# Fourth feed-forward of a gated eight-sublayer block: the gates of the first 512 tokens made apart from the rest, with four buffers for the turned gates

## What was changed

The last part of the gate chain (ranks, the best four, the scaling to sum one) becomes `best_four`, run for the first four token tiles ahead of the step loop, and for the other twelve within step 0, behind the low hidden parts of step 1 and ahead of the first scaling. gT gets a buffer for each group of 512 tokens; a copy into it no longer waits for a write-out. TensorE turns groups 1 to 3 in steps 2 to 4 instead of 1 to 3, and VectorE copies them at the end of steps 1 to 3. GpSimd clears the old semaphores after the weights of two experts instead of first.

```diff
--- before.py
+++ after.py
@@ -2026,7 +2026,7 @@
         pr = sb("pr", [P, NT, E])
         m1 = sb("m1", [P, NT])
         gates = sb("gates", [P, NT, E])
-        gT = sb("gT", [E, CT])
+        gT = sb("gT", [E, NC, CT])
         cmp1, cmp2 = (sums[:, 2 * i:2 * i + 2, :].rearrange("p s n -> p (s n)").rearrange("p (t e f) -> p t e f", e=E, f=E)
                       for i in range(2))
         rank = sb("rank", [P, NT, E])
@@ -2044,7 +2044,7 @@
                 def gate_rows(q):
                     sp.wait_ge(gT_copied, q + 1)
                     sp.dma_start(c.gate_rows[:, q * CT:(q + 1) * CT],
-                                 gT[:]).then_inc(rows_out, 16)
+                                 gT[:, q, :]).then_inc(rows_out, 16)
                     sp.wait_ge(rows_out, 16 * (q + 1))
 
                 def load_gates(q):
@@ -2099,8 +2099,7 @@
                         pe.matmul(Y, w2l[:, part], high, start=False, stop=(f == FT - 1)).then_inc(used, 1)
 
                 def turn_gates(q):
-                    if q == 0:
-                        pe.wait_ge(gates_ready, 1)
+                    pe.wait_ge(gates_ready, 1 if q == 0 else 2)
                     need(pe, gT_copied, q)
                     for t in range(CH):
                         m = pe.transpose(GB[0:E, t * P:(t + 1) * P], gates[:, CH * q + t, :], c.ident[:])
@@ -2123,8 +2122,10 @@
                     q, e = K[k]
                     if k + 1 < len(K):
                         up(k + 1)
-                    if k < NC:
-                        turn_gates(k)
+                    if k == 0:
+                        turn_gates(0)
+                    if 2 <= k <= NC:
+                        turn_gates(k - 1)
                     down(k)
                     if e == 1 and q >= 1:
                         turn_sum(q - 1)
@@ -2157,7 +2158,6 @@
 
             @block.gpsimd
             def _(g):
-                c.clear_spent(g)
                 for s, all_loads in w["loaded"]:
                     g.wait_ge(s, all_loads)
 
@@ -2171,6 +2171,8 @@
                     if e == 0:
                         low(0)
                     g.tensor_copy(w2h[:, cols(e)], w["W2"][:, cols(e)]).then_inc(w2h_ready, 1)
+                    if e == 1:
+                        c.clear_spent(g)
                 low(1)
                 for k in range(len(K)):
                     q, e = K[k]
@@ -2241,33 +2243,55 @@
                 chain(v.tensor_reduce(m1[:], pr[:], AX.X, ALU.add))
                 chain(v.reciprocal(m1[:], m1[:]))
                 chain(v.tensor_tensor(pr[:], pr[:], b8(m1[:]), ALU.mult))
-                v.tensor_tensor(cmp1, other(pr[:]), mine(pr[:]), ALU.is_gt)
-                chain(v.tensor_tensor(cmp2, other(pr[:]), mine(pr[:]), ALU.is_equal))
-                chain(v.tensor_tensor(cmp2.rearrange("p t e f -> p t (e f)"),
-                                      cmp2.rearrange("p t e f -> p t (e f)"),
-                                      w["before"].rearrange("p (a n) -> p a n", a=1).broadcast_to([P, NT, E * E]), ALU.mult))
-                chain(v.tensor_tensor(cmp1, cmp1, cmp2, ALU.add))
-                chain(v.tensor_reduce(rank[:], cmp1, AX.X, ALU.add))
-                chain(v.tensor_single_scalar(rank[:], rank[:], 4.0, ALU.is_lt))
-                chain(v.tensor_tensor(pr[:], pr[:], rank[:], ALU.mult))
-                chain(v.tensor_reduce(m1[:], pr[:], AX.X, ALU.add))
-                chain(v.reciprocal(m1[:], m1[:]))
-                chain(v.tensor_tensor(pr[:], pr[:], b8(m1[:]), ALU.mult))
-                v.tensor_scalar(gates[:], pr[:], tgate, None, ALU.mult).then_inc(gates_ready, 1)
+
+                def best_four(T, part):
+                    n = T.stop - T.start
+                    p = pr[:, T, :]
+                    c1, c2 = cmp1[:, 0:n], cmp2[:, 0:n]
+                    theirs = p.rearrange("p t (a e) -> p t a e", a=1).broadcast_to([P, n, E, E])
+                    ours = p.rearrange("p t (e a) -> p t e a", a=1).broadcast_to([P, n, E, E])
+                    per_token = m1[:, T].rearrange("p (t a) -> p t a", a=1).broadcast_to([P, n, E])
+                    if part == 0:
+                        v.tensor_tensor(c1, theirs, ours, ALU.is_gt)
+                        chain(v.tensor_tensor(c2, theirs, ours, ALU.is_equal))
+                    elif part == 1:
+                        chain(v.tensor_tensor(c2.rearrange("p t e f -> p t (e f)"), c2.rearrange("p t e f -> p t (e f)"),
+                                              w["before"].rearrange("p (a n) -> p a n", a=1).broadcast_to([P, n, E * E]),
+                                              ALU.mult))
+                        chain(v.tensor_tensor(c1, c1, c2, ALU.add))
+                    elif part == 2:
+                        chain(v.tensor_reduce(rank[:, T, :], c1, AX.X, ALU.add))
+                        chain(v.tensor_single_scalar(rank[:, T, :], rank[:, T, :], 4.0, ALU.is_lt))
+                        chain(v.tensor_tensor(p, p, rank[:, T, :], ALU.mult))
+                    else:
+                        chain(v.tensor_reduce(m1[:, T], p, AX.X, ALU.add))
+                        chain(v.reciprocal(m1[:, T], m1[:, T]))
+                        chain(v.tensor_tensor(p, p, per_token, ALU.mult))
+                        v.tensor_scalar(gates[:, T, :], p, tgate, None, ALU.mult).then_inc(gates_ready, 1)
+
+                def place_gates(q):
+                    v.wait_ge(gT_ready, q + 1)
+                    v.tensor_copy(gT[:, q, :], GB[0:E, :]).then_inc(gT_copied, 1)
+
+                for part in range(4):
+                    best_four(slice(0, CH), part)
                 hidden_low(0)
                 for k in range(len(K)):
                     q, e = K[k]
-                    if k < NC:
-                        v.wait_ge(gT_ready, k + 1)
-                        need(v, rows_out, 16 * k)
-                        v.tensor_copy(gT[:], GB[0:E, :]).then_inc(gT_copied, 1)
+                    if k == 0:
+                        place_gates(0)
                     if q == 0 and e + 1 < E:
                         w2_low(e + 1)
                     if q == 0 and e + 2 < E:
                         w1_low(e + 2)
                     if k + 1 < len(K):
                         hidden_low(k + 1)
+                    if k == 0:
+                        for part in range(4):
+                            best_four(slice(CH, NT), part)
                     scale(k)
+                    if 1 <= k < NC:
+                        place_gates(k)
                     if e == 1 and q >= 1:
                         add_x(q - 1)
                 add_x(NC - 1)
```

## The computation

```python
def _L3_ffn_ref(x, router_w, up_w, down_w):
    H = 512
    E = 8
    K = 4
    router_logits = jnp.einsum('bsd,de->bse', x, router_w)
    routing_weights = jax.nn.softmax(router_logits, axis=-1)
    topk_weights, topk_indices = jax.lax.top_k(routing_weights, K)
    topk_weights = topk_weights / jnp.sum(topk_weights, axis=-1, keepdims=True)
    h = jnp.einsum('bsd,edh->bseh', x, up_w)
    h = jax.nn.gelu(h)
    expert_outputs = jnp.einsum('bseh,ehd->bsed', h, down_w)
    gathered = jnp.take_along_axis(expert_outputs, topk_indices[:, :, :, None], axis=2)
    output = jnp.sum(topk_weights[:, :, :, None] * gathered, axis=2)
    return output
...
x = x + jnp.tanh(g_ffn[3]) * _L3_ffn_ref(_layernorm(x, axis=-1), L3_ffn_router_w, L3_ffn_up_w, L3_ffn_down_w)
```

## The kernel as it stood

| | before |
|---|---|
| median of 3 runs | 1521.91 us |
| lowest to highest | 1521.24 to 1523.77 us |
| profiled execution, its own time | 1519.31 us |
| its span | 1517.6 us |
| TensorE busy | 1276.3 us (84%) |
| VectorE busy | 1013.7 us (67%) |
| ScalarE busy | 784.2 us (52%) |
| GpSimd busy | 589.1 us (39%) |

### Profiler output for the unedited kernel

One profiled execution on the slowest core, in us unless ns is written; L12 is line 12 of the kernel. 1 busy time (PEld: TensorE's weight loads), 2 busy tenths in 40 slices (PEclk: granted clock), 3 DMA queues, 4 the chain that ended last, 5 costly groups with the idle time before them and its releaser, 6 DMA issues. The chain is left out here.

```text
span 1517.6 us, 29026 instructions
## 1 busy us (share of the span) xinstructions
PE 1276.3 (84%) x9236; PEld 1043.7 (69%) x9236; DVE 1013.7 (67%) x3165; ACT 784.2 (52%) x1905; POOL 589.1 (39%) x985
## 2 busy tenths in 40 slices
PE   3899878996699999999685888862957899689998
PEld 2677655896588888888583666642946777468887
DVE  5788544355587777778466778752336888577776
ACT  1456543200687777777430545551312556358886
POOL 6477710001344444444354001123235778612222
PEclk9999979898799999999895999985976999789999
DMA  3753020000900000000004652201226642042120
GB/s 70 109 71 57 11 70 1 1 2 11 256 21 5 2 5 5 1 2 2 1 1 59 103 89 43 41 10 28 41 55 107 110 73 30 1 76 65 46 53 14
DMA packets 68198, 66.22 MB, mean 44 GB/s; under 512 B 8769, under 2 KB 55874, under 8 KB 68050
## 3 DMA queue, kind: packets, MB, share of 16 engines
q1 hardware_dynamic: 66290, 60.76, 21.3%
q0 software_dynamic: 1760, 3.61, 1.3%
HBM read 31.36 MB, written 12.58 MB: 29 GB/s over the span
## 5 line engine op out<-in xcount | busy, mean ns | idle before, releaser
L2812 POOL TENSOR_SCALAR L_pn<-L_pn,L_rs 128x256 f32<-128x256 f32 x128 | 138.7, 1084 | 191.1 <-DVE L_rs L2834 188.4
L483 ACT ACTIVATE L_pt<-bank 128x384 f32<-128x384 f32 x256 | 122.4, 492 | 73.8 <-PE bank L353 72.4
L587 POOL TENSOR_SCALAR_AFFINE_SELECT L_pt<-L_pt 128x254 f32<-128x254 f32 x256 | 105.3, 411 | 79.3 <-ACT L_pt L483 77.6
L342 PE MATMUL bank<-L_k_stack,L_q_stack 128*128 128x192 f32 x512 | 124.5, 333 | 8.5 <-DVE L_mx L652 8.5
L2768 ACT ACTIVATE L_pn<-bank,L_nm 128x256 f32<-128x256 f32 x256 | 119.6, 474 | 23.2 <-DVE L_nm L2857 23.2
L2210 DVE TENSOR_TENSOR F_hl<-F_hs,F_hh 128x512 fp32r<-128x512 f32 x128 | 102.2, 824 | 36.0 <-ACT F_hh L2147 35.9
L593 POOL TENSOR_SCALAR_AFFINE_SELECT L_pt<-L_pt 128x254 f32<-128x254 f32 x256 | 105.2, 411 | 0.0
L1257 DVE TENSOR_REDUCE L_mx<-bank 128x2 f32<-128x512 f32 x128 | 85.1, 680 | 29.4 <-PE bank L954 28.8
L353 PE MATMUL bank<-L_q_stack,L_k_stack 128*128 128x192 f32 x512 | 101.0, 283 | 4.2 <-DMA L_q_stack<-L_sh 4.0
L342 PEld LDWEIGHTS bank<-L_k_stack,L_q_stack 128*128 128x128 f32 x512 | 92.5, 211 | 14.0 <-DVE L_mx L652 11.8
L2857 DVE TENSOR_REDUCE L_nm<-bank 128x2 f32<-128x512 f32 x128 | 87.6, 685 | 19.0 <-PE bank L2644 18.0
(11 more groups left out here) (463 smaller groups left out, 3688.0 us busy)
## 6 DMA issues: line engine op xcount, KB each, us to landing
L_q_stack<-L_parts SPq DMA_DIRECT2D x144, 64.0 KB
L_k_stack<-L_parts SPq DMA_DIRECT2D x144, 64.0 KB
expert_rows<-zrow SPq DMA_DIRECT2D x8, 1024.0 KB, 9.8
F_gb<-gate_rows SPq DMA_DIRECT2D x32, 256.0 KB, 4.0
L_ct<-in_ctxT SPq DMA_DIRECT2D x32, 128.0 KB, 4.9
place_middle<-in_F_W SPq DMA_DIRECT2D x16, 256.0 KB, 5.4
place_last<-in_F_W SPq DMA_DIRECT2D x16, 256.0 KB, 4.9
place_first<-in_F_W SPq DMA_DIRECT2D x9, 256.0 KB
```

Of the source, the lines that this page charges most:

```text
L342: m = pe.matmul(NPS[n % 2][:, t * W:(t + 1) * W], QS[:, r, h, t * P:(t + 1) * P], KS[:, r, h, lo[t]:lo[t] + W], start=not masked, stop=Tru ...
L483: act.activation(pt[:, n % PR, :, :], src, ACT.Exp, scale=scale).then_inc(p_ready, 1)
L587: g.affine_select(out=far, in_=far, compare_op=ALU.is_ge, fill=0.0, base=-1, pattern=[[WINDOW, TPB], [-1, P - 1]], channel_multiplier=1).t ...
L2812: g.tensor_scalar(pn[:, n % 4, 0, :], pn[:, n % 4, 0, :], rs[:, n % 4, 0:1], None, ALU.mult).then_inc(norm0_ready, 1)
```

## Measured

New time over old: 0.9937, so faster.

| | before | after |
|---|---|---|
| median | 1522.51 us (4 runs) | 1512.51 us (4 runs) |
| lowest to highest | 1521.24 to 1523.77 us | 1510.42 to 1516.07 us |
| profiled execution, its own time | 1519.31 us | 1516.07 us |
| its span | 1517.6 us | 1514.3 us |
| stage of the change: first logit matmul to end of span | 1517.6 - 1308.25 = 209.4 us | 1514.3 - 1312.29 = 202.0 us |

The ratio is 0.9937, 95% interval 0.9916 to 0.9958: the kernel became 6.4 to 12.8 us faster, 9.6 at the centre. The two profiled executions differ by less, because the stage of the change starts 4 us later in the second one, behind sublayers whose code is the same.

A forecast was written before the change was run, and what follows sets the result against it. The prediction took TensorE, held up twice by VectorE, as the engine to watch at the start of the fourth feed-forward. It summed -5.0 - 2.5 - 4.5 - 1.0 + 6.0 = -7 us to 1515 us, range 1511 to 1519.

The forecast's parts named there:

- The first 5.0 us wait and its slow clock go: Start of the fourth feed-forward: TensorE no longer waits 5.0 us for all tokens' gates, nor loses 2.5 us to slow clock.
- this wait, as 5 to 6 us: TensorE waits for low parts of W1 behind the moved three quarters of the chain: 5 to 6 us, +6.0 in the sum.
- first wait against new wait: TensorE at the fourth feed-forward: -5.0 and -2.5 us for the gates, against +6.0 us for low parts of W1.
- Four buffers remove the 4.5 us: TensorE's 4.5 us wait for W1's low part, behind VectorE's third copy of turned gates, goes with four buffers: -4.5 us.
- the slow clock behind the second wait: Slow TensorE clock after the 4.5 us wait for W1's low part: replaced by slow clock behind the moved chain, no own term.
- The forecast length of the moved work: VectorE: three quarters of the gate chain, about 7.8 us, ahead of the first scaling and low parts of W1.
- 3.5 to 4.5: VectorE's gate chain for the first quarter of the tokens: some 3.5 to 4.5 us, with fixed costs and GpSimd beside it.
- "1 us" for the later clearing of semaphores: Start of the fourth feed-forward: weight splits come earlier, so the logits are copied before 1317.01 us; 1 us gained.

## Review

### Why the total was right, and which of its parts were not

The prediction was 1515 us, 7 us less than the 1521.91 then known, with 1511 to 1519 as range; the median came out at 1512.51, and the stage of the change 7.3 us shorter. The main cause is that the wait for the write-out of the turned gates is gone. In the kernel before, VectorE idled 6.31 us ahead of its third copy of turned gates, and the low part of W1 that TensorE needed stood behind that copy. Four buffers alone, put into the kernel before, shortened the stage from 209.4 to 202.5 us, 6.9 of the 7.3. The later copies that come with the split remove the same wait once more. The split itself only exchanged one wait of TensorE for another.

- "The first 5.0 us wait and its slow clock go" was right as an event: the first down product starts 6.6 us earlier in the stage, and the clock was 1.00 in the seven microseconds around it. As a gain it was not: three quarters of the best-four work moved ahead of the low part of W1 for expert 3, and TensorE waits 4.9 us there. With the best-four work of those 1536 tokens left out of the changed kernel, the stage fell by 6.4 us more, wait and slow clock together. The prediction had foreseen this wait, as 5 to 6 us, and put 6.0 into its sum.
- The split, first wait against new wait, was forecast as -7.5 + 6.0 = -1.5 us. With everything else of the change in place, the chain whole and the copies at their old places, the stage took 200.7 us against 202.0: split and later copies together show +1.3 us, at the edge of what one trace tells, and no gain.
- "Four buffers remove the 4.5 us" was mis-sized: they gave 6.9 us. The sum had set the slow clock behind the second wait against the one behind the new wait and counted neither; in the first trace of the kernel before it was 0.76 over 1353 to 1360 us, or 7 x 0.24 = 1.7 us, and behind the new wait again 0.76 over seven microseconds. Put where they arise, the same terms are -4.5 - 1.7 = -6.2 us for the buffers and -7.5 + 6.0 + 1.7 = +0.2 for the split, each within about 1 us of what was measured.
- The forecast length of the moved work, 7.8 us, was three quarters of the 10.4 us of the whole chain. It took 6.4 us, and the first quarter took 5.4 us, not 3.5 to 4.5.
- The prediction missed that the change removes the wait for the write-out twice. With one buffer put back into the changed kernel, no copy waited for a write-out, the stage took 202.8 us, and the kernel 1513.78 us, ratio 0.9934 against 0.9937. There the second write-out was issued at 1349.2 us, 10.2 us after the last of the eight spread loads, and stands behind none of them. So the buffers are enough without the split, and the split with its later copies, beside the later clearing, is enough without the buffers; whether the later copies would do without the split was not tried.
- "1 us" for the later clearing of semaphores was too low. With the clearing back in front the stage was 2.5 us longer; added to the buffers alone it took off 1.8 us (202.5 to 200.7). GpSimd's first cast comes 4.0 us earlier in the stage, and the copy of the logits 1.74 us.
- Added one after the other in this order, the parts are -6.9 (buffers), -1.8 (clearing) and +1.3 (split and later copies). In another order they differ: taken out of the whole change, the buffers were worth 0.8 us and the clearing 2.5. The prediction had -4.5, -1.0 and -1.5. That its sum met the stage so closely was in part luck: the gains of the buffers and of the clearing were too small by 2.4 and 0.8 us, and that of the split too large by 2.8.
- The median fell 9.6 us (6.4 to 12.8), the stage 6.6 to 8.6 by two traces of the kernel before, one of the changed kernel and one of the changed kernel with one buffer. The code ahead of the stage is the same; in eight traces the stage began anywhere from 1306.2 to 1312.3 us. Whether the 1 to 3 us between the two are more than this spread stays open.

### What to carry to other kernels

When an engine waits for a buffer to be written out, ask what else stands behind that wait in its order, and what the write-out is queued behind: here a 16 KB write-out cost TensorE 4.5 us through a copy that had nothing to do with the product that waited. Before splitting a chain, look at what stands behind the place where the moved part lands; here it was put ahead of weights that the next product needed, and the wait came back at 4.9 us. (A place behind those weights was not tried.) A change made of several parts should be measured part by part, since a total that fits says little about them, and in both orders, since two parts can remove the same wait.

### What the runs showed of the hardware

- A small write-out queued behind large loads waits for them. In the kernel before, the second write-out was issued from 1342.1 to 1343.5 us and the copy that waited for it started at 1350.85, while eight 256 KB loads kept the DMA engines full (share 1.01 over 1338 to 1344); the first write-out, with nothing before it, had landed 1.5 us after its own issue, when the loads that wait for it were issued (1333.41 and 1334.90).
- Clearing the semaphores of one sublayer kept GpSimd's first cast back by 4.0 us at the head of the stage, and the next cast by about 0.2 us behind five queued operations: it started 0.14 us after the one before ended (1316.66 and 1316.80), where casts without clears between them start some 0.05 us before that. The Trainium skill, "Advanced Engine Details and Errata", section Sequencer and Instruction Queues, says that engine instructions go into a queue (eight deep for GpSimd by its table) while the sequencer goes on; the trace agrees, with 0.2 us behind five operations against 4.0 behind none.
- VectorE operations with two inputs in SBUF and GpSimd operations hold each other up. In the kernel before, a 128x128 multiply took 1.256 us beside a GpSimd subtraction, and another one 0.292 us with GpSimd idle; GpSimd's casts took 1.60 us beside VectorE's 128x1024 operations against 0.61. The Trainium skill, "SBUF — State Buffer", section SBUF: two separate sides, tells of a port pair that the two lock for whole instructions, and the trace agrees: the 1.256 us multiply ended 0.15 us after the subtraction (1327.88 + 1.26 and 1327.73 + 1.26). This is a part of why a quarter of the chain took 5.4 us, beside GpSimd, and the other three quarters, with GpSimd idle, only 6.4: one 128x256 addition took 1.39 us beside a GpSimd subtraction and 0.72 us in the run with the clearing in front, where it stood beside casts.
- The clock behind the same wait differs between executions. In two traces of the kernel before it was 0.67 and 0.50 over 45 to 50 us into the stage, and the next copy came 1.3 us later at the lower one, 0.3 us of which were there before the wait had ended. In the changed kernel with four buffers and with one it was 0.66 and 0.50 over 30 to 35 us, behind a wait that ended at 30.4 us in both.
